# The split x of the convolution moved up by 32 bytes in SBUF

### What is the reference?

```python
# inputs (2, 2048, 1024) float32, conv_w (3, 1024, 768)
x = lax.conv_general_dilated(inputs, conv_w, window_strides=(1,), padding='SAME',
                             dimension_numbers=('NWC', 'WIO', 'NWC')) + conv_b
q, k, v = jnp.split(x, 3, axis=-1)
# ... attention, projection, layer norm, feed-forward, layer norm
```

### What does the change do?

A tensor of 8 float32 (32 bytes) per partition is allocated ahead of `x_split` and never used. `x_split` and the tensors allocated after it in the convolution (`conv_m`, `mask_by_phase`, `conv_bias`) thereby lie 32 bytes higher. They are freed at the end of the convolution; nothing that lives later moves. No instruction is added or taken away.

```diff
         lbuf = sb("conv_l", [P, 2 * QUAD * UQ], F32)
+        sb("x_split_shift", [P, MASK_ROWS // QUAD], F32)
         xs = sb("x_split", [P, XS, 2, 2, CPG, UQ], F32R)
         mbuf = sb("conv_m", [P, 2, 2 * 2 * UQ], F32)
```

### What does the profiler show before the change?

The page is one execution under the profiler, slowest core; times in us unless marked ns, Lnnn a source line. Parts: engine busy times, 40 slices in busy tenths (PEclk is TensorE's granted clock), DMA queues, the critical chain, the costliest instruction groups (busy, mean ns, idle before and its releaser), DMA issues. The chain is left out here.

```text
span 1652.8 us, 29301 instructions
## 1 busy us (share of the span) xinstructions
PE 1566.8 (95%) x10816; PEld 1397.9 (85%) x10816; DVE 1183.8 (72%) x2785; ACT 610.5 (37%) x1729; POOL 260.7 (16%) x227
## 2 busy tenths in 40 slices
PE   6998999699938999999999999899999999999998
PEld 6998999699936888888888888689898988989897
DVE  6858857776656666666666667778878877887884
ACT  4223322322225776767667667611111111111110
POOL 0000000000001100101001010433333333333331
PEclk9999999899969999999999999999999999999999
DMA  7886564667850010110101021411121122112111
GB/s 291 329 277 259 211 214 164 210 232 270 292 195 6 2 52 1 51 51 0 51 0 51 28 80 54 143 62 58 62 81 57 57 74 69 57 67 76 57 42 51
DMA packets 55157, 181.05 MB, mean 110 GB/s; under 512 B 5552, under 2 KB 13872, under 8 KB 48432
## 3 DMA queue, kind: packets, MB, share of 16 engines
q1 hardware_dynamic: 53360, 173.81, 30.3%
q10 hardware_dynamic: 1728, 6.29, 1.0%
HBM read 125.49 MB, written 54.53 MB: 109 GB/s over the span
## 5 line engine op out<-in xcount | busy, mean ns | idle before, releaser
L588 PE MATMUL conv_acc<-x_split,weights 128*128 128x256 f32 x3456 | 423.6, 286 | 39.7 <-DVE weights L497 14.6
L588 PEld LDWEIGHTS conv_acc<-x_split,weights 128*128 128x128 f32 x3456 | 421.0, 194 | 42.2 <-issue 20.3
L1522 PE MATMUL ps_f<-weights 128*128 128x266 f32 (+2 forms) x1728 | 329.6, 344 | 0.0
L1522 PEld LDWEIGHTS ps_f<-weights 128*128 128x128 f32 x1728 | 277.5, 189 | 23.8
L1010 DVE CUSTOM_DVE_ANT_0 scores_and_probs<-ps_scores,causal_mask 128x128 f32<-128x128 f32 x512 | 118.6, 287 | 126.1 <-PE ps_scores L1130 122.2
L917 ACT ACTIVATE scores_and_probs<-scores_and_probs,score_neg_max 128x128 f32<-128x128 f32 x512 | 197.9, 392 | 4.8 <-DVE score_neg_max L1015 4.7
L1358 ACT ACTIVATE gate_exp<-h_and_gate,gate_neg_max 128x8 f32<-128x8 f32 x32 | 9.6, 301 | 349.6 <-DVE gate_neg_max L1433 349.6
L1101 PE MATMUL ps_v<-weights 128*128 128x512 f32 x384 | 106.2, 413 | 30.1 <-PEq L134 24.9
L355 ACT ACTIVATE x_split<-x_planes 128x1024 fp32r<-128x1024 f32 x48 | 51.0, 1062 | 210.7 <-PE conv_acc L588 166.6
L1522 PE MATMUL ps_f<-late_weights,weights 128*128 128x266 f32 (+2 forms) x576 | 116.1, 337 | 0.0
L475 DVE TENSOR_TENSOR x_split<-x_planes,x_split 128x1024 fp32r<-128x1024 f32 x48 | 58.7, 1223 | 75.3 <-ACT x_split L355 75.0
(11 more groups left out here) (136 smaller groups left out, 2355.8 us busy)
## 6 DMA issues: line engine op xcount, KB each, us to landing
x_raw<-in_xT SPq DMA_DIRECT2D x32, 1028.0 KB, 6.8
conv_tile<-in_x SPq DMA_DIRECT2D x32, 512.0 KB, 3.8
out<-out_tile SPq DMA_DIRECT2D x32, 512.0 KB, 2.7
conv_tile<-convT_scratch SPq DMA_DIRECT2D x16, 768.0 KB, 6.4
conv_tile<-in_conv_w SPq DMA_DIRECT2D x8, 1152.0 KB, 6.7
weight_stage<-in_conv_w SPq DMA_DIRECT2D x8, 1152.0 KB, 9.0
ce_scratch<-conv_l SPq DMA_DIRECT2D x16, 512.0 KB, 7.8
x_planes<-ce_scratch SPq DMA_DIRECT2D x16, 512.0 KB, 4.4
```

Of the source, the lines that this page charges most:

```text
L588: last = nc.tensor.matmul(acc[f][:, k, :], w[:, c, a, k, f * P:(f + 1) * P], xs[:, j % XS, b, k, c % CPG, :], start=(c == 0 and k == 0 and ...
L1522: mm = nc.tensor.matmul(ps_f[par][n][:, 0:b0 - a0], x1T[:, par, a, kc, :], wf[kc][:, b, a0:b0], start=(kc == 0 and k == 0), stop=(n == 2 a ...
```

### How long did it take before?

| | us |
|---|---|
| time, median of 3 runs | 1656.67 (1656.15 to 1661.89) |
| profiled execution, its own time | 1654.62 |
| its span | 1652.8 |
| TensorE busy | 1566.8 (95% of the span) |
| VectorE busy | 1183.8 (72%) |
| ScalarE busy | 610.5 (37%) |
| GpSimd busy | 260.7 (16%) |

### Did it help?

The edit hardly moved the run time (-0.34%).

| | before | after |
|---|---|---|
| time, median (lowest to highest) | 1656.90 us (1654.97 to 1662.59) | 1651.16 us (1648.27 to 1655.03) |
| ratio, 95% interval | | 0.9966 [0.9954, 0.9978] |
| profiled execution, its own time | 1654.62 us | 1649.32 us |
| its span | 1652.8 us | 1647.5 us |

A forecast was written before the change was run, and what follows sets the result against it. The prediction took TensorE's pace in the convolution as the bound. Its only term, no effect of the start, summed to 0 us, with some 8 us of uncertainty either way, giving 1657 us, range 1645 to 1674 us.

The forecast's parts named there:

- What bounds the kernel there: In the convolution TensorE sets the pace: 3,456 matmuls keep it busy for 423.6 us, with 39.7 us of idle before them.
- a nanosecond at 3.5 us: In the convolution, any nanosecond that the new start costs is paid up to 3,456 times, 3.5 us.
- The pace: In steady full-clock stretches of the convolution, 85 to 86 matmuls start in 10 us, about 117 ns each, against 107 ns.
- the most that could be gained: In the convolution, a better start of the moving operand could give back about 10 ns per matmul, 35 us at most.
- the same pace: By column the convolution's 117 ns was put level with the feed-forward layer, 0.457 ns against 0.454.
- no effect of the start: On the convolution's matmuls the moving operand's start was expected to change nothing: 0 us, some 8 us either way.
- mixed starts: In the feed-forward layer, 512-column reads mostly not at multiples of 64 bytes were said to cost nothing within about 2%.
- What the prediction said of the writes: ScalarE's and VectorE's writes were expected to show no effect behind a TensorE that is busy anyway.
- The rival named: Convolution reads touch 17 pieces of 64 bytes, not 16: 23 us more, 1680 us; slower by over 0.5% had chance 0.27.

### Why the time fell, and where the prediction went wrong

The main cause: the convolution's matmuls start 117.1 ns apart instead of 120.0, because the split x, the moving operand, no longer lies a multiple of 256 bytes from the weights, but 32 bytes off one. TensorE loads the weights of the next matmul while this one runs: the load starts 2 ns after the matmul ahead of it, and in a steady window of 10 us weight loads and matmuls were both busy for all of it. 2.85 ns on some 3,370 matmuls is 9.6 us. The address itself is not the cause: with weights and split x both moved by 32 bytes the spacing was 120.0 ns and the time 1656.67 us, as before; with the weights alone off by 32 bytes it was 116.9 ns and 1650.2 us. Nor is the odd multiple of 32: with 64 bytes in front of the split x it was 116.2 ns and 1652.7 us. With the split x alone off by 32 bytes, and the tensors behind it at their old alignment, it was 117.0 ns and 1652.2 us. That the extra over 106.7 ns (an estimate: half of the 213.3 ns at a granted clock of 0.50) comes from the read of the weights is only pointed to: a kernel that loaded half of the weight columns in the old layout had 113.9 ns in the mean, an extra of 7.2 ns instead of 13.3, but also 70 spacings of 120.0.

Point by point:

- **What bounds the kernel there** was right: TensorE's pace in the convolution sets its length, and a nanosecond per matmul counts thousands of times. The prediction priced a nanosecond at 3.5 us; the measured 2.85 ns were worth 9.6 us of pace, and 5.7 us at the end.
- **The pace was misread**: the prediction took 117 ns from 85 to 86 matmuls in windows of 10 us. Such a count holds every matmul that overlaps the window, also those that began ahead of it, and one lasts 0.28 us. The spacing of the single starts was 120.0 ns, so the extra was 13.3 ns and not 10, and the most that could be gained 46 us and not 35. Both are counted from the 107 ns that the prediction gives 256 columns. The trace shows it only at the lower clock: at a granted clock of 0.50 the spacing was 213.3 ns, twice 106.7; at the full clock the fastest units ran at 113.3 ns. It also hid a sign: by column the convolution ran at 0.469 ns and not 0.457, 3% slower than the 0.454 of the feed-forward layer that the prediction called the same pace.
- **The step that failed** is the comparison that led to "no effect of the start", the only term of the sum, put at 0 us; it measured 9.6 us of pace. The prediction compared 512-column matmuls with moving operands at multiples of 64 bytes (the output projection, 232.5 ns) and at mixed starts (the feed-forward layer, 232.8 and 228 ns), and concluded that starts cost nothing. It asked about the moving operand's own start, which does not matter in the convolution (119.99 ns with both operands moved by 32 bytes), and left out its distance from the weights, which does (116.9 to 117.1 ns at 32 bytes off). Its reference was no aligned case either: in that projection the stationary operand, `y_split`, lies at 177,184, a multiple of 32 that is odd, while the moving rows lie at multiples of 128 from 16,512; the two were 32 bytes off a multiple of 128 already. And the mean of the mixed starts hid a spread: by single starts in the trace of the kernel before, the spacings within a group of 24 such matmuls go from 224 to 240 ns by their place in the group, within 3 ns the same in all 32 groups. Last, the comparison resolved 2%, hardly less than the 2.4% by which the pace moved. What the prediction said of the writes held: those of ScalarE into the split x took 1062 ns in the mean before and after, those of VectorE 1223 ns.
- **The rival named** (17 pieces of 64 bytes instead of 16, 23 us slower) had the wrong sign. No run shows a cost for a moving operand that starts off a multiple of 64 bytes: the kernel with the split x at an odd multiple of 32 and the old distance kept its 120.0 ns. That each piece of 64 bytes costs time was a supposition of the author, and the runs bear out none of it.
- **The size**: 1657 us was forecast, 1651.2 measured, inside the range of 1645 to 1674 us and within 0.5%. That the effect on the time is small was right, that it is nothing was not: the ratio's interval, 0.9954 to 0.9978, does not reach 1. That it came out inside the range is partly luck: no step of the prediction gave 9.6 us of pace, nor that 4 of them would not reach the end.
- **Where the rest of the pace went**: the convolution ended 7.0 us earlier and the attention started 5.7 us earlier. Within the convolution TensorE was idle for 41.2 us instead of 39.7; in the six kernels with a faster pace that idle time was 40.4 to 44.4 us, in the two with 120.0 ns 39.7 and 37.4. The wait ahead of the attention was 24.9 us before and 26.2 after, but 26.9 in the kernel with weights and split x both moved, at 120.0 ns, so a loss there is not shown.

With the same instructions, the distance of the two operands alone moves the spacing from 120.0 to 116.2 ns. By what means it does was not measured and stays open, as does the period: with the split x moved by 128 bytes the spacing was 118.8 ns, between the fast and the slow layouts.

### What carries over to other kernels?

Where TensorE is the limit and every matmul loads new weights, look at the addresses of the moving and the stationary operand together: here a distance of 0 modulo 256 bytes cost 120.0 ns per matmul of 256 columns, and 32 or 64 bytes off it 116 to 117. Which distance is slow has to be measured case by case: in the same kernel the attention's 512-column matmuls for queries and keys, whose operands lie a multiple of 512 bytes apart, start 230.4 ns apart, less than the 233.0 of the output projection, whose distance is 32 bytes off a multiple of 128. Read a pace from single starts, or from a long unbroken run in the timeline, not from a count in a short window. And do not expect all of a faster pace at the end: here 5.7 of 9.6 us were left.

### What did the runs show of the hardware that was not expected?

- The distance does not fix one pace. With 64 bytes in front of the split x the units of the second sweep ran at 113.3 ns and those of the first and third at 117.8, in one layout; with the change itself units ran at 116.7 or 117.8. A pace could change at a break: with 64 bytes the first unit ran at 117.8 ns up to a spacing of 153 ns, and its last 70 spacings at 113.3. At the old distance all twelve units stood at 120.0 ns, in both kernels that had it with all weight columns. What chooses the pace of a stretch was not measured.
- At a granted clock of 0.50 the layouts do not differ. In the timeline of the kernel before, TensorE comes out of a wait of 7.9 us at a granted clock of 0.50:

```profile
168.03 4.22 PE L588 MATMUL conv_acc<-x_split,weights 128*128 128x256 f32 x19 [7.91 <-ACT conv_y L384]
```

```profile
165.50:171.50 6.00, 3.47 (x16) 0.50 0.45 138
```

  Its matmuls then start 212 to 214 ns apart (213.3 in the mean); from the return to the full clock on they start 120 ns apart again. In all eight kernels the spacings of 205 to 220 ns, 53 to 89 in each, have a mean of 213.3 to 213.5 ns, whatever the distance and also with half of the weight columns. Half of that, 106.7 ns, is the estimate used above for 256 columns at the full clock; over it lie 13.3 ns in the slowest layout here and 6.7 in the best stretch.
